# Reordering DMA issues, filter-row splits and GpSimd work in a fused convolution and top-8 routing kernel

### Which function is being tuned?

```python
K = 2.0 * jnp.einsum('hn,hnl->hl', Ct, jnp.exp(P)).real      # one filter per channel
y = jnp.fft.irfft(rfft(u, 2 * L) * rfft(K, 2 * L)[None])[..., :L] + u * D[:, None]
flat = (y * mask[:, None, :]).reshape(T, L)
scores = jax.nn.softmax(flat @ router_weight.T + router_bias, axis=-1)
topk_w, topk_idx = jax.lax.top_k(scores, 8)                    # w_dense: these eight, else 0
out = x + flat * topk_w.sum(-1, keepdims=True) + w_dense @ expert_bias
```

### Which lines change?

SyncE now sends, in each group, the filter row, the store of group g-3, the tiles, the input of group g+2 and the residual input, in this order; before, the input of group g+2 came first and the store came behind the tiles. VectorE splits the filter row of group g+2 near the end of group g; before, it did so behind the first masked eviction of group g+1. GpSimd adds pairs at the start of its group, and waits with the phases for the kept scores; it no longer waits for the tables at k = 2. VectorE makes the tables ahead of the first mix, and ScalarE splits the pairs ahead of its table work.

```diff
@@ SyncE
             def group(g, it, k):
+                if there(g + 1):
+                    write_filter(g + 1)
+                if there(g - 3):
+                    sp.wait_ge(final, 2 * g - 4)
+                    sp.dma_start(out[g - 3], zs[(k - 3) % 4][:, :, :, :].rearrange("p c j b -> p (c j b)"))\
+                      .then_inc(out_stored[(k - 3) % 4], 16)
+                if there(g + 1):
+                    load_tiles(g + 1, k + 1)
                 if there(g + 2):
                     sp.wait_ge(u_lo_ready, g + 1)
                     if paired(g):
                         sp.wait_ge(s_ready, g)
                     sp.dma_start(us[k % 2][:, :, :, :], x_rev[g + 2]).then_inc(u_loaded[k % 2], 16)
-                if there(g + 1):
-                    write_filter(g + 1)
-                    load_tiles(g + 1, k + 1)
-                if there(g - 3):
-                    sp.wait_ge(final, 2 * g - 4)
-                    sp.dma_start(out[g - 3], ...)
@@ GpSimd
             def group(g, it, k):
+                if paired(g + 1):
+                    add_pairs(g + 1, it + (k + 1) // UNROLL, (k + 1) % UNROLL)
                 if k == 0 and there(g + UNROLL):
-                    pool.wait_ge(u_lo_ready, g + 2)
+                    if there(g - 1):
+                        pool.wait_ge(kept_step, 2 * g)
                     phases(it + 1)
-                if k == 2 and there(g + UNROLL - k):
-                    pool.wait_ge(tab_dve, STEPS * it + 2 * STEPS)
                 if there(g - 2):
                     residual(g - 2, it, k - 2, 0)
-                if paired(g + 1):
-                    add_pairs(g + 1, it + (k + 1) // UNROLL, (k + 1) % UNROLL)
-                if there(g - 2):
                     residual(g - 2, it, k - 2, 1)
@@ ScalarE
+                if paired(g + 1):
+                    split_pairs(g + 1)
                 if k == 1 and there(g + UNROLL - k):
                     tables(it + 1)
-                if paired(g + 1):
-                    split_pairs(g + 1)
@@ VectorE
                 masked(g, it, k, 0, 0)
                 if there(g + 1):
-                    if not (isinstance(g, int) and g == 0):
-                        split_filter(g + 1)
                     split(g + 1, k + 1)
@@
                 if there(g - 1):
                     weigh(g - 1)
+                if tables_next and k == 2:
+                    make_tables(it + 1, 0, HB, *steady)
                 if there(g - 2):
                     mix(g - 2, k - 2, 0)
                     scale(g - 2, k - 2, 1)
-                if tables_next and k == 2:
-                    make_tables(it + 1, 0, HB, *steady)
                 masked(g, it, k, 0, 1)
@@
                 if there(g - 1):
                     low_weights(g - 1)
+                if there(g + 2):
+                    split_filter(g + 2)
                 if paired(g):
                     masked_evens(g, k)
```

More of the change, by code:

```diff
@@ L306, in group @@
                     sp.dma_start(us[k % 2][:, :, :, :], x_rev[g + 2]).then_inc(u_loaded[k % 2], 16)
-                if there(g + 1):
-                    write_filter(g + 1)
-                    load_tiles(g + 1, k + 1)
-                if there(g - 3):
-                    sp.wait_ge(final, 2 * g - 4)
-                    sp.dma_start(out[g - 3], zs[(k - 3) % 4][:, :, :, :].rearrange("p c j b -> p (c j b)"))\
-                      .then_inc(out_stored[(k - 3) % 4], 16)
                 if there(g - 1):
```

### Where does the old version spend its time?

How to read it: one execution, slowest core, us unless ns; L and a number is a source line. 1 busy time by engine, 2 the same in 40 slices (tenths; PEclk the granted TensorE clock), 3 DMA queues, 4 the chain that set the end, 5 groups by cost and what they waited for, 6 DMA issues and landing times.

```text
span 633.2 us, 11099 instructions
## 1 busy us (share of the span) xinstructions
PE 574.0 (91%) x3675; PEld 487.0 (77%) x3675; DVE 487.8 (77%) x940; ACT 208.4 (33%) x426; POOL 239.3 (38%) x148
## 2 busy tenths in 40 slices
PE   0698999999999999999989899999999999988996
PEld 0476888888877887788877788778777887877884
DVE  7867877987699876977779776897769886755775
ACT  4116333263324432343322533244223433322110
POOL 2241045433372244633443333712337314223334
PEclk9998999999999999999999999999999999999999
DMA  6377788898888888988888988888898888888853
GB/s 213 96 255 244 282 263 338 316 353 319 308 298 302 318 325 330 339 288 299 294 315 309 344 313 298 286 297 337 314 348 290 292 300 313 336 323 300 313 221 132
DMA packets 69512, 186.14 MB, mean 294 GB/s; under 512 B 8692, under 2 KB 40436, under 8 KB 57332
## 3 DMA queue, kind: packets, MB, share of 16 engines
q1 hardware_dynamic: 69492, 185.89, 81.4%
HBM read 151.14 MB, written 34.73 MB: 294 GB/s over the span
## 4 chain that ended last, share of the span: by engine, by line
DMA 48%; PE 26%; DVE 11%; issue 7%; SPq 7%; POOL 1%; ACT 0%; DVEq 0%
DMA out_dram<-zs 35%; DMA filters<-k_parts 12%; PE y L1080 10%; PE y L1091 7%; SPq L284 3%; PE bank_t L1125 3%; DVE ph_int L624 2%; PE bias_p L1168 2%; SPq L279 1%; SPq L288 1%; PE bias_p L1170 1%; DVE zs L815 1%; DVE k_parts L781 1%; DVE u_lo L787 1%; DMA toe<-filters 1%
## 5 line engine op out<-in xcount | busy, mean ns | idle before, releaser
L367 POOL TENSOR_TENSOR zs<-zs,xs 128x1024 f32<-128x1024 f32 x62 | 148.7, 2400 | 304.6 <-DVE zs L870 183.9
L1080 PE MATMUL y<-u_hi,toe 128*128 128x512 f32 (+3 forms) x768 | 208.3, 346 | 2.1 <-DMA toe<-filters 2.1
L1080 PEld LDWEIGHTS y<-u_hi,toe 128*128 128x128 f32 x768 | 135.9, 191 | 13.3 <-DMA toe<-filters 2.9
L1080 PE MATMUL y<-u_lo,toe 128*128 128x512 f32 (+3 forms) x384 | 132.8, 354 | 0.0
L1091 PE MATMUL y<-u_hi,toe_g 128*128 128x512 f32 x480 | 119.0, 321 | 0.0
L815 DVE TENSOR_TENSOR zs<-y,mask 128x512 f32<-128x512 f32 x68 | 46.6, 687 | 61.5 <-DMA out_dram<-zs 44.4
L1091 PEld LDWEIGHTS y<-u_hi,toe_g 128*128 128x128 f32 x480 | 85.6, 189 | 5.0
L1080 PEld LDWEIGHTS y<-u_lo,toe 128*128 128x128 f32 x384 | 72.7, 189 | 7.7
L870 DVE TENSOR_TENSOR zs<-zs,bias_p 128x1024 f32<-128x1024 f32 x62 | 75.1, 1212 | 3.2 <-PE bias_p L1170 3.2
L1091 PE MATMUL y<-u_lo,toe_g 128*128 128x512 f32 x240 | 77.2, 322 | 0.0
L861 DVE TENSOR_TENSOR zs<-zs,bank_s 128x1024 f32<-128x1024 f32 x62 | 75.0, 1210 | 0.5 <-PE bank_s L1155 0.5
(11 more groups left out here) (154 smaller groups left out, 778.0 us busy)
## 6 DMA issues: line engine op xcount, KB each, us to landing
us<-in_x_rev SPq DMA_DIRECT2D x32, 1024.0 KB, 9.9
toe_g<-filters SPq DMA_DIRECT2D x32, 1024.0 KB, 8.8
xs<-in_x SPq DMA_DIRECT2D x32, 1024.0 KB, 12.9
toe<-filters SPq DMA_DIRECT2D x31, 1024.0 KB, 5.4
out_dram<-zs SPq DMA_DIRECT2D x31, 1024.0 KB, 10.8
toe_f<-filters SPq DMA_DIRECT2D x60, 256.0 KB, 6.5
filters<-k_parts SPq DMA_DIRECT2D x32, 34.0 KB
out_dram<-zs SPq DMA_DIRECT2D x2, 512.0 KB, 2.7
```

What stands on the lines that cost most here:

```text
L367: nc.gpsimd.tensor_tensor(zs[k % 4][:, cs, :, :], zs[k % 4][:, cs, :, :], xs[k % 2][:, cs, :, :], ALU.add).then_inc(final, 1)
L1080: ins = nc.tensor.matmul(y[j][:, lo:hi, :], tiles[k % 2][:, part, d * P:(d + 1) * P], u[:, lo - d:hi - d, j, :], start=(n == 0), stop=(n = ...
```

### How fast was the old version?

| What | Value |
|---|---|
| median of 3 runs | 632.92 us |
| profiled execution, its own time | 635.42 us |
| its span in the trace | 633.2 us |
| TensorE busy | 574.0 us (91%) |
| VectorE busy | 487.8 us (77%) |
| GpSimd busy | 239.3 us (38%) |
| ScalarE busy | 208.4 us (33%) |
| DMA moved, mean rate | 186.14 MB, 294 GB/s |
| `out_dram` store, issue to landing (median) | 10.8 us |
| `toe` load, issue to landing (median) | 5.4 us |
| `toe_g` load, issue to landing (median) | 8.8 us |
| VectorE idle before L815, ended by the store's landing | 44.4 us |

### What was expected?

TensorE was taken as nearly full, losing 18.7 us before the weight sums to a ring of waits through the store. 632.9 - 18.7 - 2 = 612, plus 2 us for new waits: 614 us, range 606 to 626 us.

### Faster or slower?

Faster: a run takes 0.76% less time than it did.

The changed kernel took 629.13 us (median of 15 runs, 626.03 to 633.49) against 633.89 us for the kernel before in the same runs: a ratio of 0.9924, 95% interval 0.9903 to 0.9945. It is faster by 0.8%, a quarter of the gain that was forecast. Of the runs told further down one execution lay more than 1.5% above the fastest of its kernel (623.84 us, with the phases started early); it counts in that kernel's median but not in its ratio.

The account below looks back on a forecast made before the run.

Parts of the forecast that it names:

- The bottleneck: TensorE, nearly full from 60 to 590 us: 24.9 us idle in three main waits, 18.7 us of it before the weight sums.
- the ring: Once per group: store lands (10.87 us), VectorE's masked eviction, filter row split, its write (4.52 us), tiles, next store; opening saves 18.7 us.
- the term for new waits: Allowance of 2 us added to the sum of 612 us for new waits, giving 614 us.
- the groups where VectorE's phase reduction: Groups where phase reduction meets GpSimd's residual: claimed to stay as they were.
- 2 us off the wait before the logits: Pairs first frees ScalarE at k = 2, worth perhaps a third of the 6.2 us before the logits.
- The small gain forecast at k = 2: ScalarE freed at k = 2 by pairs first, counted as 2 us in the sum.
- The way to a slower kernel: Tiles queued behind the store land at the group's end; TensorE waits about 1 us in 30 groups: 644 us; slower: 0.08.

### Why was the prediction wrong?

**The bottleneck and the ring were right.** The forecast said that the store's landing, VectorE's masked eviction, the filter row and the tiles waited for one another in a ring, once per group, that TensorE lost 18.7 us in it at the weight sums, 4.3 us of them unnamed in the list, and that the new order would end this wait. It did: no such wait is left from 60 to 590 us, and VectorE's wait for the store's landing (44.4 us before) left its list. With only SyncE's new order and the earlier split of the filter row the kernel took 621.15 us, 11.4 us less than before, without any other part of the change. Which of the two parts brings this was not tried.

**The step that failed is the term for new waits.** The forecast set the groups where VectorE's phase reduction (the rounding of the phases) meets GpSimd's residual as unchanged, took 2 us off the wait before the logits, and allowed 2 us for all new waits. In fact TensorE's wait before the logits rose from 6.2 to 13.0 us, its wait before the score transposes to 3.8 us, and its wait at the bias matmuls from 2.7 to 3.9 us: 11.8 us more, of 18.7 us won. TensorE's clock, which the forecast left out, took some more: summed over stretches of 5 us from 60 to 590 us, the part of the clock that was not granted comes to 3.4 us in the profiled execution of the changed kernel and to nothing in that of the kernel before, an estimate of what the lower clock can have cost. The diff held the cause: the phases now wait for the kept scores. That starts them about 3 us later in the group, and behind them stand both residuals (GpSimd's pairs, which stood between the two before, now come first), 5.07 us of GpSimd work, which then cover VectorE's two reduction steps. One residual met one step before; now each step meets one.

**The main cause of the small gain is that one gate.** With the phases started behind the input's low part again, and all else as changed, the kernel took 615.92 us instead of 629.13 us (ratios to the kernel before 0.9728 and 0.9924): the gate alone costs about 13 us, and without it the change would have come out 2 us from the 614 us forecast. TensorE's listed waits fell by 11.7 us between the two (20.7 to 9.0 us, 60 to 590 us), and without the gate no stretch from 60 to 590 us was short of the full clock.

**How the gate costs time.** The two engines hold each other, instruction by instruction: VectorE's steps beside GpSimd's residuals, and in one run GpSimd's pair sum beside VectorE's steps, 3.34 us instead of 1.28. The second reduction step, which reads two tiles in SBUF, took 3.05 us behind a residual and 0.96 us alone; VectorE's instructions with one operand in PSUM (the mix, 1.21 us) took as long as ever while GpSimd made the phases. The Trainium skill, page "SBUF — State Buffer", section "Who interferes with whom", says that "A DVE instruction with two SBUF inputs contends with a GpSimd instruction that reads SBUF"; this trace agrees, 3.05 against 0.96 us. The first step reads only one tile and was held too, 1.85 us against 0.55, which that sentence does not cover. Freeing these two instructions was not enough. When the residuals were made to wait until these two steps were done, the steps took 0.54 and 0.96 us, but three of the next instructions on VectorE were held for 3.8 us, TensorE waited up to 2.8 us in the group behind, and the kernel took 631.19 us. Part of that is TensorE's clock: the two of ten executions with a mean granted clock of 0.987 took 625.25 and 625.91 us, the others, at 0.969 to 0.975, 629.72 us or more. When the reduction was moved out of the way instead, the kernel took 620.21 us. Starting the phases early costs VectorE 1.6 us at the kept scores, and that is the cheaper place: 615.92 us.

The cycle of four groups on TensorE is taken from the starts of the logits matmuls behind k = 0 and averaged over five cycles from about 120 us on. The groups that wait for nothing take 17.3 us (17.25), so four take 69.0 us. The cycle puts the kernels in nearly the same order as the time, but shows less of what the full change loses, since there the last groups, behind these cycles, were slow too. The clock is the median over the executions of each kernel's mean granted clock.

| Kernel | Median time, us | Four groups, us | Clock |
|---|---|---|---|
| before | 632.5 to 633.9 | 73.9 | 0.993 |
| full change | 629.13 | 72.6 | 0.984 |
| GpSimd, ScalarE and table parts alone | 632.44 | 73.9 | 0.983 |
| residuals behind the reduction | 631.19 | 74.0 | 0.972 |
| SyncE's order and filter split alone | 621.15 | 72.1 | 0.993 |
| full change, reduction one group later | 620.21 | 72.0 | 0.986 |
| full change, phases early | 615.92 | 71.1 | 0.993 |

**The small gain forecast at k = 2 was not isolated.** ScalarE was to be freed there by making pairs first, for about 2 us. Pairs first, the early tables, ScalarE's order and the wait that GpSimd no longer makes at k = 2 are together, with the phases left early, worth about 5 us (621.15 against 615.92 us), at the edge of the noise: the intervals of the two ratios, 0.9762 to 0.9838 and 0.9683 to 0.9772, just overlap. Which of the parts brings it was not tried.

**The way to a slower kernel did not happen.** Tiles behind the store were to land late and stop TensorE. The `toe` load's median went only from 5.4 to 6.2 us, and no wait for it shows between 60 and 590 us; the store itself landed in 5.3 instead of 10.8 us.

**What the late input load costs stays partly open.** Sent last, it makes ScalarE wait 56.5 us in total, and in the last groups, where no phases are made, TensorE's groups took 17.7 to 19.0 us and not 17.3. But where only the reduction was moved, with the loads in the same order, this wait fell to 14.5 us and those groups ran at 17.3 us. In the runs where the first two steps stay ahead of the filter row it was 34.7 us (the steps not held) to 67.2 us. So it seems to follow mostly from the filter row that is late at k = 0, when little is in the DMA queue: from 116 to 121 us the DMA engines' share is 0.20. This is argued from these runs; the place of the load was not tried by a run of its own.

### What carries over to other kernels?

When a diff opens a ring of waits, price the new gates in it with the same care: follow what stands behind the delayed work on its own engine, and look which instructions of the other engine it will then cover. An engine that is busy 39% of the time can still cost the kernel when its work falls just before a hand-over. Where two engines hold each other, the cure is to place the meeting where the next engine has slack: moving one side of it can only change which instruction is held, as it did when the residuals were made to wait. And where the waits grow longer, look at TensorE's granted clock beside them, since the list of waits does not hold what a lower clock costs.

### What was not expected of the hardware?

The store's landing time halved, from 10.8 to 5.3 us at the same 1,024 KB, when it was sent ahead of the tiles and no longer behind them. With SyncE's order and the filter split alone it was 6.3 us; with all the other parts of the change and the old order it stayed at 10.8 us.

TensorE's clock fell after some of the 2.5 us waits and not after others. The views by stretch of the changed kernel (busy us and instructions of each engine, then granted clock, DMA share, GB/s) show both, around the logits at 120.83 and at 194.09 us:

```profile
116.00:121.00 5.00, 2.47 (x18) 1.99 (x18) 4.91 (x6) 1.92 (x1) 2.59 (x1) 0.97 0.20 82
121.00:126.00 5.00, 5.00 (x29) 3.18 (x30) 4.97 (x5) 0.47 (x1) 1.27 (x1) 0.69 0.87 295
...
189.00:194.00 5.00, 2.56 (x18) 2.08 (x16) 4.90 (x6) 1.92 (x1) 2.84 (x2) 1.00 0.41 172
194.00:199.00 5.00, 4.91 (x38) 3.97 (x38) 5.00 (x5) 0.48 (x1) 1.27 (x1) 1.00 0.84 281
```

After the wait of 2.53 us at 120.83 us the mean granted clock was 0.69 for five microseconds, part of them at the lower of the two levels (1.2 instead of 2.4 GHz), and the sixteen logits matmuls took 3.56 us; after 2.52 us it stayed at 1.00 and they took 1.95 us. So such a wait can cost 1.6 us more than its length. In the profiled executions where no listed wait was over 1.8 us the mean clock was 0.992 to 0.993 (the kernel before; phases early; SyncE's order and filter split alone), and 0.969 where six waits were up to 2.8 us long (residuals behind the reduction). There a whole stretch of 5 us behind a wait of 2.81 us ran at the lower level:

```profile
130.00:135.00 5.00, 4.66 (x17) 4.37 (x18) 3.24 (x4) 3.16 (x4) 3.56 (x2) 0.50 1.05 374
```
